# Decoder layer, one core: softmax sums spread by transfers, first routing one period earlier, value products in twos

**Profiler page.** One profiled execution on the slowest core, in us unless ns is written; L12 is line 12 of the kernel. 1 busy time (PEld: TensorE's weight loads), 2 busy tenths in 40 slices (PEclk: granted clock), 3 DMA queues, 4 the chain that ended last, 5 costly groups with the idle time before them and its releaser, 6 DMA issues.

```text
span 561.2 us, 16983 instructions
## 1 busy us (share of the span) xinstructions
PE 510.6 (91%) x6481; PEld 427.9 (76%) x6481; DVE 395.4 (70%) x808; ACT 322.5 (57%) x500; POOL 286.9 (51%) x213
## 2 busy tenths in 40 slices
PE   2699998799999999999999999999999885999991
PEld 1456665377888888888888888888888783999991
DVE  4867577876777877877778788788787783434552
ACT  2457665437657657566576676675766562036760
POOL 4485415584674573664755736637552016523331
PEclk9879999979999999999999999999999998799997
DMA  6007203767854836737539357376374337411103
GB/s 252 1 2 271 80 3 71 165 148 173 208 111 113 186 105 148 156 91 192 118 102 211 90 138 164 96 179 132 88 167 97 72 115 278 160 48 50 49 24 122
DMA packets 27616, 69.77 MB, mean 124 GB/s; under 512 B 11676, under 2 KB 16012, under 8 KB 27492
## 3 DMA queue, kind: packets, MB, share of 16 engines
q1 hardware_dynamic: 26248, 66.00, 46.7%
q0 software_dynamic: 1184, 2.44, 1.2%
q10 hardware_dynamic: 144, 0.77, 0.4%
HBM read 27.88 MB, written 7.82 MB: 64 GB/s over the span
## 4 chain that ended last, share of the span: by engine, by line
PE 68%; DVE 6%; ACT 3%; issue 2%; POOL 2%; DMA 2%; ACTq 0%; SPq 0%; POOLq 0%
PE PS L1816 16%; PE PS L1840 14%; PE PS L1856 14%; PE PS L2003 7%; PE PS L255 5%; DVE chunk_max L1492 4%; PE PS L2017 3%; PE PS L1869 2%; ACT k_full L269 2%; PE PS L1870 2%; PE PS L1871 2%; POOL slots L1323 2%; PE PS L1877 1%; PE PS L1865 1%; DMA both_parts<-parts 1%
## 5 line engine op out<-in xcount | busy, mean ns | idle before, releaser
L1492 DVE TENSOR_REDUCE chunk_max<-PS 128x1 f32<-128x500 f32 x336 | 212.5, 673 | 56.6 <-PE PS L1816 56.6
L1382 ACT ACTIVATE P<-PS 125x896 f32<-125x896 f32 x192 | 171.4, 914 | 125.4 <-PE PS L1840 123.0
L1816 PE MATMUL PS<-k_hi,q_block_hi 128*128 128x500 f32 x336 | 130.6, 438 | 4.7 <-DVE chunk_max L1492 2.6
L278 POOL TENSOR_TENSOR k_lo<-k_full,k_hi 128x500 fp32r<-128x500 f32 x48 | 60.6, 1264 | 133.3 <-ACT k_full L269 133.3
L1840 PE MATMUL PS<-q_stack,k_stack 97*125 97x224 f32 x768 | 120.8, 281 | 1.4 <-ACT P L1382 1.2
L1840 PEld LDWEIGHTS PS<-q_stack,k_stack 97*125 97x125 f32 x768 | 108.8, 190 | 15.0 <-ACT P L1382 5.4
L1856 PE MATMUL PS<-P,values 125*32 125x112 f32 x3072 | 83.8, 261 | 0.8 <-issue 0.7
L1856 PEld LDWEIGHTS PS<-P,values 125*32 125x32 f32 x3072 | 72.0, 110 | 15.3 <-issue 9.8
L1816 PEld LDWEIGHTS PS<-k_hi,q_block_hi 128*128 128x128 f32 x336 | 61.8, 194 | 24.6 <-DVE chunk_max L1492 12.4
L255 PE MATMUL PS<-mats,ctxT 128*125 128x128 f32 x384 | 50.0, 274 | 0.0
L1285 POOL TENSOR_TENSOR ctx_lo<-ctxT,ctx_hi 128x1500 fp32r<-128x1500 f32 x14 | 47.7, 3406 | 1.1
(11 more groups left out here) (205 smaller groups left out, 708.4 us busy)
## 6 DMA issues: line engine op xcount, KB each, us to landing
k_stack<-k_hi SPq DMA_DIRECT2D x128, 187.5 KB, 4.6
k_stack<-k_lo SPq DMA_DIRECT2D x64, 187.5 KB, 4.4
ctxT<-ctx_in SPq DMA_DIRECT2D x15, 750.0 KB, 4.2
slots<-slots_in SPq DMA_DIRECT2D x1, 4615.0 KB
experts<-wgu_in SPq DMA_DIRECT2D x8, 512.0 KB, 6.2
experts<-wd_in SPq DMA_DIRECT2D x8, 256.0 KB, 8.1
tokens<-slots SPq DMA_DIRECT2D x21, 65.0 KB, 1.8
both_parts<-parts SPq DMA_DIRECT2D x4, 256.0 KB, 3.4
```

The costliest lines, as they stand in the source:

```text
L278: nc.gpsimd.tensor_tensor(k_lo[:, j, k], k_full[:, k], k_hi[:, j, k].bitcast(F32), ALU.subtract).then_inc(k_lo_ready, 1)
L1382: nc.scalar.activation(P[:, t % RING, :].rearrange("p (a n) -> p a n", a=2), PS[0:KR, 2 * (t % 2):2 * (t % 2) + 2, 0:HALF], ACT.Exp).then_ ...
L1492: nc.vector.tensor_reduce(out=chunk_max[:, n // KC, n % KC:n % KC + 1], in_=PS[:, max_bank(b, n), 0:KW], axis=AX.X, op=ALU.max).then_inc(m ...
L1816: nc.tensor.matmul(PS[:, max_bank(b, n), 0:KW], q_block_hi[:, j, 128 * t:128 * t + 128], k_hi[:, j, KW * c:KW * c + KW], start=True, stop= ...
```

**Timings so far.**

| | before |
|---|---|
| time, median of 3 runs | 565.56 us (560.63 to 567.5) |
| profiled execution: time / span | 563.36 us / 561.2 us |
| busy TensorE / VectorE / ScalarE / GpSimd | 91% / 70% / 57% / 51% |
| value products L1856 | 83.8 us |
| scores L1840 | 120.8 us |
| exponentials L1382 | 171.4 us, 914 ns each |
| reciprocals L1514 | 26.9 us, 845 ns each, 32 of them |

**Reference program.**

```python
x = x + attn(_layernorm(x))                       # token and channel diffusion
x = x + xattn(_layernorm(x), ctx_1024)            # 16 x 56 queries, 1500 keys, 16 heads of 8
x = x + moe(_layernorm(x))                        # 8 experts, the best 2 for each token

# xattn
scores = einsum('bhqd,bhkd->bhqk', q, k) / sqrt(8)
ctx = einsum('bhqk,bhkd->bhqd', softmax(scores), v)
out = ctx @ wo.T + bo

# moe
top_v, top_i = top_k(x_flat @ gate_w.T, 2)
probs = softmax(top_v)
out = sum over e of combine[e] * ((silu(x_flat @ wg[e].T) * (x_flat @ wu[e].T)) @ wd[e].T)
```

**Modification.** The sums of a batch no longer go through TensorE in fifteen of the sixteen batches. ScalarE copies the tile in another order of columns, stores the four rows of sums to DRAM, twice each, on its own queue (slot 1), and in slot 3, after waiting for the store, loads them back spread over 128 partitions. VectorE inverts once, 112 columns, in slot 5 instead of twice in slots 3 and 4. Only the last batch still has its product on TensorE, as two of 112 columns that accumulate. The first routing (seven pairs) has its statistics, normalization, turning and router product in the last period but one, and its choice at slot 0 of the last. The value products of the last two periods are done in twos. The last count has its first product ahead of the wait.

```diff
+        sums = nc.dram_tensor("sums", (4, 2, 4 * N), F32, kind="Internal").ap()
...
-            SUMS_SLOT, DEN_SLOT, INVERT_SLOTS, SCALE_SLOT, OUT_SLOT = 1, 2, [3, 4], 4, 8
-            RING, QUAD, WEIGH_SLOTS = 6, 4, [0, 5, 9]
+            SUMS_SLOT, SPREAD_SLOT, INVERT_SLOT, SCALE_SLOT, OUT_SLOT = 1, 3, 5, 5, 8
+            RING, WEIGH_SLOTS = 6, {0: range(-4, 0), 5: range(0, 4), 9: range(4, 8)}
+            LAST_SLOTS = {0: range(-2, 0), 3: range(0, 2), 5: range(2, 4), 7: range(4, 6), 9: range(6, 8), 11: range(8, 10)}
+            LAST_BUT_ONE_SLOTS = {0: range(-4, 0), 5: range(0, 4), 8: range(4, 6), 10: range(6, 8), 11: range(8, 10)}
...
-            NORM_GROUPS = [(0, range(0, HP)), (1, range(HP, PAIRS - 1)), (1, range(PAIRS - 1, PAIRS))]
+            NORM_GROUPS = [range(0, HP), range(HP, PAIRS - 2), range(PAIRS - 2, PAIRS - 1), range(PAIRS - 1, PAIRS)]
...
-                    layernorm_power(pool, 6, slice(0, PAIRS - 1))
-                    pool.wait_ge(y3_ready, 2)
+                    layernorm_power(pool, 6, slice(0, PAIRS - 2))
+                    layernorm_power(pool, 7, slice(PAIRS - 2, PAIRS - 1))
+                    pool.wait_ge(y3_ready, 3)
...
                     place_rows(0, range(0, 3))
-                    layernorm_power(pool, 7, slice(PAIRS - 1, PAIRS))
+                    layernorm_power(pool, 8, slice(PAIRS - 1, PAIRS))
                     place_rows(0, range(3, PAIRS - 1))
...
+                    def store_sums(b):
+                        act.wait_ge(o_copied, b + 1)
+                        nc.scalar.dma_start(sums, heads_sum[16:128:32, :].unsqueeze(1).broadcast_to([4, 2, 4 * N])
+                                            ).then_inc(sums_stored, 16)
+
+                    def spread_sums(b):
+                        act.wait_ge(sums_stored, 16 * (b + 1))
+                        by_side = sums.rearrange("k c (e n) -> (k c e) n", e=2).unsqueeze(1).broadcast_to([16, 8, 2 * N])
+                        nc.scalar.dma_start(sums_spread[:, :], by_side).then_inc(sums_loaded, 16)
...
-                    def invert(b, a):
-                        half = slice(2 * N * a, 2 * N * a + 2 * N)
-                        dve.wait_ge(den_done, b + 1)
-                        nc.vector.reciprocal(heads_inverse[:, half], DEN[:, half]).then_inc(den_inverted, 1)
+                    def invert(b):
+                        last = isinstance(b, int) and b == B - 1
+                        dve.wait_ge(*(den_done, 1) if last else (sums_loaded, 16 * (b + 1)))
+                        nc.vector.reciprocal(heads_inverse[:, :], DEN if last else sums_spread[:, :]).then_inc(den_inverted, 1)
...
-                        if t == 1:
-                            copy_turned(0)
-                            copy_turned(1)
+                        if t == 0:
+                            dve.wait_ge(routed, 1)
...
-                        if t == SCALE_SLOT:
                             route(0)
...
+                                if isinstance(b, int) and b == B - 2 and t == OUT_SLOT:
+                                    dve.wait_ge(rstd_ready, 7)
+                                    for g in range(2):
+                                        norm_pairs(g)
...
+                            if isinstance(b, int) and b == B - 2 and t == 5:
+                                dve.wait_ge(x2_ready, PAIRS - 2)
+                                norm_stats(range(PAIRS - 2))
...
                             if isinstance(b, int) and b == B - 2 and t == OUT_SLOT:
                                 dve.wait_ge(x2_ready, PAIRS - 1)
-                                norm_stats(range(PAIRS - 1))
-                                dve.wait_ge(rstd_ready, 7)
-                                for g in range(2):
-                                    norm_pairs(g)
+                                norm_stats(range(PAIRS - 2, PAIRS - 1))
+                                copy_turned(0)
+                                dve.wait_ge(rstd_ready, 8)
+                                norm_pairs(2)
+                                copy_turned(1)
+                                copy_turned(2)
...
-                    def denominators(b):
-
-                        pe.wait_ge(o_copied, b + 1)
-                        nc.tensor.matmul(DEN, C["den"], heads_sum[:, :], start=True, stop=True
-                                         ).then_inc(den_done, 1)
+                    def last_denominators():
+
+                        pe.wait_ge(o_copied, B)
+                        for e in range(2):
+                            last = nc.tensor.matmul(DEN, C["den"][:, 128 * e:128 * e + 128],
+                                                    heads_sum[:, 2 * N * e:2 * N * e + 2 * N], start=(e == 0), stop=(e == 1))
+                        last.then_inc(den_done, 1)
...
-                    def last_period(t):
-
-                        if t == 1:
+                    def last_but_one(t):
+
+                        if t == 8:
                             turn_group(0)
                             turn_group(1)
-                        if t == 3:
-                            route_logits(0)
-                        if t == 8:
-                            count_tokens(0)
+                        if t == 9:
+                            turn_group(2)
+                        if t == 10:
+                            route_logits(0, range(0, PAIRS - 2), 2)
+                        if t == 11:
+                            route_logits(0, range(PAIRS - 2, PAIRS - 1), 3)
...
-                                if t == DEN_SLOT:
-                                    denominators(b - 1)
...
+                            slots_of = WEIGH_SLOTS
+                            if isinstance(b, int) and b >= B - 2:
+                                slots_of = LAST_BUT_ONE_SLOTS if b == B - 2 else LAST_SLOTS
+                            for w in slots_of.get(t, ()):
...
-                    for w in range(QUAD):
-                        weigh(B - 1, 1, KT - QUAD + w)
-                    denominators(B - 1)
+                    for w in range(KT - 2, KT):
+                        weigh(B - 1, 1, w)
+                    last_denominators()
+                    count_ahead()
                     project_out(PAIRS - 1)
```

More of the change, by code:

```diff
@@ L77, in shape_constants @@
     head = (row[:, None] // DH == np.arange(H)[None, :]) * 1.0
-    den = (row[:, None] == 32 * (row[None, :] // 32) + 16) * 1.0
+    side = np.where(row[None, :] % 32 < 16, row[None, :] % 32 // 8, row[None, :] % 32 // 24)
+    own_sum = row[:, None] == 32 * (row[None, :] // 32) + 16
+    den = np.concatenate([(own_sum & (side == e)) * 1.0 for e in range(2)], axis=1)
     quarter = (row[:, None] // DH % 4 == np.arange(4)[None, :]) * 1.0
@@ L1019, in build @@
             heads_sum = sb2("heads_sum", [128, 4 * N])
-            heads_inverse = sb2("heads_inverse", [128, 4 * N])
+            sums_spread = sb2("sums_spread", [128, 2 * N])
+            heads_inverse = sb2("heads_inverse", [128, 2 * N])
             heads_out2 = sb2("heads_out2", [128, 4, 2, PITCH])
@@ L1107, in build @@
             moved = [sem(f"moved_{i}") for i in range(ROWS_RING)]
-            NORM_GROUPS = [(0, range(0, HP)), (1, range(HP, PAIRS - 1)), (1, range(PAIRS - 1, PAIRS))]
+            NORM_GROUPS = [range(0, HP), range(HP, PAIRS - 2), range(PAIRS - 2, PAIRS - 1), range(PAIRS - 1, PAIRS)]
             FREE = [index for index in TURNING_BANKS if index != BANK_OF["out", 0]]
-            NORM_BANKS = [FREE[0], FREE[1], FREE[1]]
+            NORM_BANKS = [FREE[0], FREE[1], FREE[1], FREE[0]]
             ROUTE_BANK, COUNT_BANK = FREE
@@ L1138, in build @@
             den_done = sem("den_done")
+            sums_stored = sem("sums_stored")
+            sums_loaded = sem("sums_loaded")
             den_inverted = sem("den_inverted")
@@ L1153, in build @@
             OSUM = PS[:, 6, 0:4 * N]
-            DEN = PS[:, 6, 4 * N:8 * N]
+            DEN = PS[:, 6, 4 * N:6 * N]
             OUT2 = bank("out", 0)[:, 0:D]
@@ L1387, in copy_sums @@
                         act.wait_ge(o_scaled, b + 1)
-                        nc.scalar.copy(heads_sum[:, :], OSUM).then_inc(o_copied, 1)
+                        by_side = heads_sum[:, :].rearrange("p (e r n) -> p r e n", r=2, e=2)
+                        nc.scalar.copy(by_side, OSUM.rearrange("p (r e n) -> p r e n", r=2, e=2)).then_inc(o_copied, 1)
+                    def store_sums(b):
[6 more added lines that the diff above has]
+                        nc.scalar.dma_start(sums_spread[:, :], by_side).then_inc(sums_loaded, 16)
                     for a in range(2):
@@ L1403, in period @@
                             exps(b, t)
-                            if isinstance(b, int) and b == B - 1 and t == 6:
+                            if t == SPREAD_SLOT and later(b, 1):
+                                spread_sums(b - 1)
+                            if isinstance(b, int) and b == B - 1 and t == 2:
                                 exp_weights(0)
```

(105 more changed lines are left out.)

**After the run.** Run time went up by 5.4%.

The changed kernel takes 595.06 us (median of four runs) where the kernel before took 564.75 us beside it: 5.4% slower, ratio 1.0538 (95% interval 1.0489 to 1.0587). The profiled execution took 597.09 us, its span is 595.1 us, 33.9 us more than before.

The account below looks back on a forecast made before the run. TensorE, busy 23.69 of 24 us, was taken to bound the attention periods. Product 5.3, last two periods 3, waits -1, reciprocal 0.8 and transfers -1.5 summed to 6.6 us gained: 559.0 us, range 551 to 569.

Parts of the forecast that it names:

- The price of the transfers: Store and load of the sums, two in series between copy and reciprocal: a cost of 1.5 us in all.
- a small transfer should be quicker: Store and load of the sums: each should land sooner than the 4.5 us of a k_stack load.
- I allow 1.5 us in all: Whole kernel: 1.5 us subtracted from the gain for what the transfers of the sums cost.
- strongest way to the other side: Every period: transfers take 4.5 us each, stalls hold TensorE's banks 1.5 us, 21 us over fourteen, about 578 us; chance 0.10.
- the rival: The 578 us case: ScalarE, then VectorE stall and hold TensorE's banks; chance 0.10 for slower by over 2%.
- only what leaves TensorE counts: Attention periods: TensorE bounds, so dropping the denominator product, 0.38 us in each of fourteen periods, gains 5.3 us.
- I take back 3 of those 5 us: Last two periods: value products in twos and earlier routing recover 3 us of TensorE's idle time.
- less 1 us for waits: Seventh pair's turning, awaited a period earlier, and the store, awaited two slots later: 1 us lost for both.
- The end: After the last product: one reciprocal of 112 columns replaces two, saving about 0.8 of 1.58 us.
- The last pair's chain: End of kernel: still through GpSimd's power, ten scatters queued behind; earlier first six scatters and split count gain nothing.

**Why the prediction was wrong.**

It forecast 559 us, within 2% of before; the kernel takes 595.06 us against 564.75. The main cause is one wait in ScalarE's order. ScalarE issues the store of the sums in slot 1 and in slot 3 must wait for it before it may issue the load. The store needs 4.07 to 4.93 us from issue to landing in twelve periods, so ScalarE stands still there (idle 28.8 us in all, the issue of the load counted in), and behind the wait are the two copies that empty the key bank. TensorE then waits for that bank (23.4 us in thirteen waits), and thirteen equal periods grow from 22.28 to 24.29 us, 26.1 us in all. With the load taken from constants, which need no store (the heads then stay undivided), 22.9 of these went, and the kernel took 572.7 us; with the copies of the key bank merely put ahead of the wait in the same slot, 21.8 went and it took 573.27 us.

Point by point:

- The price of the transfers, "a small transfer should be quicker" than the 4.5 us of a load of keys (k_stack, 187.5 KB) and "I allow 1.5 us in all": this is the step that failed most. The store of 7 KB took as long as such a load beside it, and the transfers with their waits cost 26 us in the equal periods alone. The rest of these, 3.15 us, stays when the load awaits no store and goes when the transfers are left out in the equal periods (289.55 us for thirteen, against 289.67 before). The forecast had this case as its strongest way to the other side, with a chance of 0.10 for any time over 2% slower, 1.5 us a period and 578 us; it was 2.0 us a period. The sum did not price what stands behind the wait: it went by ScalarE's free time, about 7 us of 24, and not by the bank that ScalarE held, which only the rival named. The Trainium skill (DMA: Bandwidth & Descriptors, in the section on the anatomy of one DMA) says that DMA engines do not wait on semaphores and that any such wait is made by the issuing sequencer before dispatch; the trace agrees, as the store lands at 317.88 us and ScalarE's issue of the load follows at 317.90. The same section, on the path of transfers that GpSimd issues, puts the fixed cost of one near 2.0 us; this store, on ScalarE's queue, took 4.57 us there, and the measurement decides.
- The gain, "only what leaves TensorE counts", 5.3 us for the product that spreads the sums: worth nothing. With the product alone taken out of the kernel before, and no transfers (the heads undivided), it took 564.45 us beside 563.7 (ratio 1.002, interval 0.9994 to 1.0045), thirteen periods 289.54 us against 289.67. I read a busy share of 99% as an engine that sets the pace; without the product TensorE still counted as busy for 285.68 of 289.54 us. But TensorE works through a round of three banks that VectorE and ScalarE empty, and in the period read it waits, where the product had stood, for VectorE to read the values and a row maximum: from the copy of the sums to the key projection 2.94 us without it, 2.95 us with it. The Trainium skill (Perfetto Trace Analysis, section Identifying the Most-Contended Engine) calls the busy share of matmuls no good measure of how close TensorE is to roofline. No run here shows its peak rate; the experiment agrees so far that at 99% busy less work for TensorE did not shorten the period.
- The last two periods, "I take back 3 of those 5 us" of TensorE's idle time, less 1 us for waits: of the wrong sign. The 5 us were read from windows of which the second, 460 to 470 us, runs past the end of the last period at 467.42; in the two periods themselves TensorE was idle 3.39 us (2.08 and 1.31). With the routing and the products in twos as changed, and transfers only for the last batch but one, the last period did become 1.7 us shorter, but the one before 3.8 us longer, 2.0 us lost together, and TensorE's idle time rose to 4.96 us. In the last period but one VectorE now makes the statistics of six pairs ahead of the row maxima, and TensorE is busy 5.66 of 8 us where it was 7.43. In the profiled execution of the changed kernel these two periods lost 8.3 us. On that kernel's chain lie, in the last period but one, the store (3.31 us), the load (4.90 us), the reciprocal, the statistics and the maxima; TensorE idled 3.12 us and then ran at a granted clock of 0.65 for 15 us. Most of the 6.3 us between the two kernels are clock: in the last period but one the same 301 matmuls kept TensorE busy for 26.08 us at a granted clock of 0.78, against 20.20 us at 1.00, while its idle time grew by 1.0 us only (4.67 against 3.65). Two other executions of the changed kernel took 591.65 and 593.02 us at a mean granted clock of 0.962 and 0.961, where the profiled one had 597.09 us at 0.951, so part of this loss probably belongs to that execution. That the waits brought the clock down was not tried; with the load two slots later these two periods, with both transfers, took 35.99 us at 1.00.
- The end, 0.8 us for one reciprocal in place of two: right for the step itself, 0.87 us instead of 1.58. That the whole stretch from the last copy of the sums to the end is 0.8 us shorter (92.99 against 93.78) is luck: in the other runs with one reciprocal there it took 93.35 to 95.55 us, and with two, in the kernel before without the product, 94.67. The last pair's chain still goes through GpSimd's power and the scatters behind it, as forecast; the earlier scatters and the split count were not tried alone.

**What to carry to other kernels.**

Before a transfer is put on the queue of an engine that also computes, list what stands behind each wait of that engine: a wait costs not its engine's idle time but the buffers that the engine would have freed. Price each leg of a round trip through DRAM at the time of the loads that run beside it until a trace says less (here loads of keys took 4.5 us, the store 4.07 to 4.93 us in twelve periods, and the load that spreads the sums 3.0 to 5.3 us in the median, by kernel), and put the copies that free banks ahead of its wait. And before work is moved off an engine because it is 99% busy, leave that work out in one run: if the time stays, the engine was not the limit there.

**What the runs showed of the hardware.**

The same store of 7 KB took 4.57 us beside the k_stack loads (DMA engines 97% busy from 316 to 320 us, in which it landed), 3.31 us in the last period but one, and 1.83 us in the last period of the kernel without transfers in the equal periods, where the expert loads ran. The chain of that kernel has it:

```profile
457.23 1.83 DMA sums<-heads_sum
```

What in the neighbouring loads makes the difference was not tried. Of the clock: in the changed kernel the granted clock was 0.99 in the eight equal periods read, 0.81 from 467 to 475 us, where TensorE was busy 4.78 of 8 us, and 0.65 from 475 to 490, that is partly at the lower of its two levels (1.2 and 2.4 GHz); in the kernel without transfers in the equal periods it stayed at 1.00 although TensorE was busy only 5.66 of 8 us in its last period but one. Ahead of the projection in that period TensorE stood idle for 3.12 us in the changed kernel, 3.12 us with the key copies ahead of the wait and 2.15 us with a load that awaits no store, and the granted clock of the period was 0.78, 0.88 and 0.75; it stood idle for 1.54 us without transfers in the equal periods and 1.65 us with the load two slots later, and the clock was 1.00 in both. No run varied this idle time alone.
